# Sharing seven PSUM banks between score maxima and exponentials by a fixed table, in an attention and mixture-of-experts block

### Which function is being tuned?

```python
Q = (x @ Wq.T + bq).reshape(b, t, HQ, HD).transpose(0, 2, 1, 3)
K = (x @ Wk.T + bk).reshape(b, t, HKV, HD).transpose(0, 2, 1, 3)
V = (x @ Wv.T + bv).reshape(b, t, HKV, HD).transpose(0, 2, 1, 3)
Q, K = _rope(Q, K)
K = jnp.repeat(K, G, axis=1)
V = jnp.repeat(V, G, axis=1)
scores = jnp.einsum('bhqd,bhkd->bhqk', Q, K) / np.sqrt(HD).astype(np.float32)
w = jax.nn.softmax(scores, axis=-1)
attn = jnp.einsum('bhqk,bhkd->bhqd', w, V)
```

### What was edited?

Seven banks become one tensor `shared`; the table `STEP_TILES` gives each maximum and exponential of a step its bank, in the order of use, and a tile waits for the last reader of its bank. In each step one of the two maximum pairs is taken as two single banks, so that 8 reductions of a period become 12. PE's order is written out for each of the four steps, and ACT saves the transposed maxima one exponential later. The last two groups, which mostly have no maxima beside them, use four banks for exponentials and put all four scores ahead of the values. Core of the diff:

```diff
+        TURN_AT = (1, G - 1)
+        BOTH = tuple(range(HALVES))
+        STEP_TILES = (
+            (("exp", 0, 1), ("exp", 1, 4), ("max", 0, BOTH, 2), ("exp", 2, 0), ("exp", 3, 5),
+             ("max", 1, (0,), 1), ("max", 1, (1,), 4)),
+            (("exp", 0, 6), ("exp", 1, 0), ("exp", 2, 2), ("max", 0, (1,), 3), ("max", 0, (0,), 4), ("exp", 3, 1),
+             ("shift", None, 6), ("max", 1, BOTH, 2)),
+            (("exp", 0, 5), ("max", 0, BOTH, 0), ("exp", 1, 6), ("exp", 2, 4), ("max", 1, (0,), 3), ("exp", 3, 4),
+             ("max", 1, (1,), 6)),
+            (("exp", 0, 2), ("exp", 1, 1), ("exp", 2, 5), ("max", 0, (1,), 0), ("exp", 3, 4), ("max", 0, (0,), 3),
+             ("max", 1, BOTH, 5)),
+        )
...
+            def take_max(g, j, i, halves=BOTH):
+                key = "max", g, j, i, halves
+                dve.wait_ge(slot_filled, slot_no_of[key] + 1)
+                nc.vector.tensor_reduce(negmax[:, g % 2, halves[0]:halves[-1] + 1, i, j],
+                                        shared[:, bank_of[key]:bank_of[key] + len(halves), :], AX_X, ALU.max,
                                         negate=True).then_inc(slot_taken, 1)
...
+            def bank_free(key):
+                for kind, n in sorted(banks_before[key].items()):
+                    pe.wait_ge(slot_taken if kind == "max" else tile_taken, n + 1)
...
+            def step_0(g):
+                shift_rows_in(g)
+                exp_scores(g, 0, 0)
+                exp_scores(g, 0, 1)
+                max_scores(g + 1, TB - 1, 0)
+                exp_scores(g, 0, 2)
+                if g > 0:
+                    values(g - 1, TB - 1)
+                exp_scores(g, 0, 3)
+                max_scores(g + 1, TB - 1, 1, (0,))
+                max_scores(g + 1, TB - 1, 1, (1,))
+            def step_1(g):
+                pe.wait_ge(qk_in[(g + 2) % SLOTS], 32 * HALVES * ((g + 2 + SLOTS - 1) // SLOTS))
+                exp_scores(g, 1, 0)
+                exp_scores(g, 1, 1)
+                exp_scores(g, 1, 2)
+                max_scores(g + 2, 0, 0, (1,))
+                values(g, 0)
+                max_scores(g + 2, 0, 0, (0,))
+                exp_scores(g, 1, 3)
+                turn_shift(g + 1)
+                max_scores(g + 2, 0, 1)
+            def step_2(g):
+                exp_scores(g, 2, 0)
+                max_scores(g + 2, 1, 0)
+                exp_scores(g, 2, 1)
+                exp_scores(g, 2, 2)
+                values(g, 1)
+                max_scores(g + 2, 1, 1, (0,))
+                exp_scores(g, 2, 3)
+                max_scores(g + 2, 1, 1, (1,))
+            def step_3(g):
+                exp_scores(g, 3, 0)
+                exp_scores(g, 3, 1)
+                exp_scores(g, 3, 2)
+                max_scores(g + 2, 2, 0, (1,))
+                exp_scores(g, 3, 3)
+                max_scores(g + 2, 2, 0, (0,))
+                values(g, 2)
+                max_scores(g + 2, 2, 1)
```

More of the change, by code:

```diff
@@ L69, in sem @@
             return ctx.enter_context(nc.semaphore(name))
[L73 to L77, removed]
+        shared = ctx.enter_context(nc.psum_tensor("shared", [P, 7, 512], F32))
+        o_bank = ctx.enter_context(nc.psum_tensor("o_bank", [P, 512], F32))[:]
+        bank = [shared[:, i, :] for i in range(6)] + [o_bank, shared[:, 6, :]]
+        last_bank = bank[7]
+        LAST_EXP_BANKS = (3, 4, 5, 6)
         B_TILES = -(-(HKV + HQ) * HD // P)
@@ L296, in adaln_attention_moe_kernel, with placed_in, next_slot, next_tile @@
         AHEAD = TB - 1
-        TURN_AT = (1, 2)
-        slot_no_of, tile_no_of = {}, {}
-        def next_slot(key):
+        TURN_AT = (1, G - 1)
[10 more added lines that the diff above has]
+        )
+        slot_no_of, tile_no_of = {}, {}
+        bank_of, banks_before, last_in = {}, {}, {}
+        def placed_in(key, kind, n, to):
+            bank_of[key] = to[0]
+            banks_before[key] = {}
+            for k in to:
+                if k in last_in:
+                    earlier, m = last_in[k]
+                    banks_before[key][earlier] = max(m, banks_before[key].get(earlier, -1))
+                last_in[k] = (kind, n)
+        def next_slot(key, *to):
             slot_no_of[key] = len(slot_no_of)
-        def next_tile(key):
+            placed_in(key, "max", slot_no_of[key], to)
+        def next_tile(key, to):
             tile_no_of[key] = len(tile_no_of)
+            placed_in(key, "exp", tile_no_of[key], (to,))
         def maxima_of(g, j):
@@ L313, in adaln_attention_moe_kernel @@
             for i in range(PAIRS):
-                next_slot(("max", n // TB, n % TB, i))
+                next_slot(("max", n // TB, n % TB, i, BOTH), 2 * i, 2 * i + 1)
+        last_tiles = 0
         for g in range(NG):
@@ L317, in adaln_attention_moe_kernel @@
                 if maxima_of(g, j)[0] < NG:
-                    for i in range(PAIRS):
-                        next_slot(("max", *maxima_of(g, j), i))
+                    for kind, i, *rest in STEP_TILES[j]:
+                        if kind == "max":
+                            halves, to = rest
+                            next_slot(("max", *maxima_of(g, j), i, halves), *range(to, to + len(halves)))
+                        else:
+                            next_tile(("exp", g, j, i) if kind == "exp" else ("shift", g + 1), rest[0])
+                    continue
                 for i in range(G):
-                    next_tile(("exp", g, j, i))
-                    if (j, i) == TURN_AT and g + 1 < NG:
-                        next_tile(("shift", g + 1))
+                    next_tile(("exp", g, j, i), LAST_EXP_BANKS[last_tiles % 4])
+                    last_tiles += 1
                 if j == 1 and g == 2 * (SENT + 1):
[L325 to L337, removed]
+                    next_slot(("out", SENT), 0)
+                    next_tile(("shift", g + 1), LAST_EXP_BANKS[last_tiles % 4])
+                    last_tiles += 1
+        next_slot(("out", NG // 2 - 1), 6)
         def exps_taken_to(g, j):
@@ L765, in save_shift @@
                 nc.scalar.copy(shift_rows[:, g % 2, :],
-                               tile_bank[tile_no_of["shift", g]][0:PARTS * G * TB, 0:P]).then_inc(tile_taken, 1)
+                               shared[0:PARTS * G * TB, bank_of["shift", g], 0:P]).then_inc(tile_taken, 1)
             def save_o(pair):
@@ L781, in _ @@
                             act.wait_ge(pv_done, TB * g + j - 1)
-                        nc.scalar.activation(probs[:, j % 2, i, :], tile_bank[n][:], ACT.Exp,
+                        nc.scalar.activation(probs[:, j % 2, i, :], shared[:, bank_of["exp", g, j, i], :], ACT.Exp,
                                              scale=SCALE).then_inc(tile_taken, 1)
@@ L919, in _ @@
             nc.vector.tensor_copy(qx[:, 0, 0, :].bitcast(F32R), bank[PLACE_BANK[0]][:]).then_inc(first_q_in, 1)
[L921 to L924, removed]
+            def take_max(g, j, i, halves=BOTH):
[3 more added lines that the diff above has]
+                                        shared[:, bank_of[key]:bank_of[key] + len(halves), :], AX_X, ALU.max,
                                         negate=True).then_inc(slot_taken, 1)
             def split_max(g):
-                dve.wait_ge(slot_taken, slot_no_of["max", g, TB - 1, PAIRS - 1] + 1)
+                if g == 0:
+                    dve.wait_ge(slot_taken, slot_no_of["max", 0, TB - 1, PAIRS - 1, BOTH] + 1)
+                else:
+                    dve.wait_ge(slot_taken, slot_no_of["max", g, TB - 1, 1, (1,)] + 1)
                 if g == 1:
@@ L961, in period @@
             def period(g):
[L963 to L973, removed]
+                take_max(g + 1, TB - 1, 0)
+                take_max(g + 1, TB - 1, 1, (0,))
+                take_max(g + 1, TB - 1, 1, (1,))
+                split_max(g + 1)
+                if g + 2 < NG:
+                    take_max(g + 2, 0, 0, (1,))
+                    take_max(g + 2, 0, 0, (0,))
+                    take_max(g + 2, 0, 1)
+                if g == 2 * (SENT + 1):
+                    norm(SENT, bank[bank_of["out", SENT]])
+                if g % 2 == 0 and 0 < g // 2 - 1 <= SENT:
+                    dve.wait_ge(den_in, 32 * (g // 2 - 1))
+                    nc.vector.reciprocal(den[:], den[:]).then_inc(rec_done, 1)
+                if g + 2 < NG:
+                    take_max(g + 2, 1, 0)
+                    take_max(g + 2, 1, 1, (0,))
+                    take_max(g + 2, 1, 1, (1,))
+                    take_max(g + 2, 2, 0, (1,))
+                    take_max(g + 2, 2, 0, (0,))
+                    take_max(g + 2, 2, 1)
             for g in range(NG - 1):
@@ L1306, in second_batch, with max_scores @@
                     mod_rows(1, [piece - 12])
[L1308 to L1315, removed]
+            def bank_free(key):
+                for kind, n in sorted(banks_before[key].items()):
+                    pe.wait_ge(slot_taken if kind == "max" else tile_taken, n + 1)
```

(50 more changed lines are left out.)

### What did one profiled run look like?

How to read it: one execution, slowest core, us unless ns; L and a number is a source line. 1 busy time by engine, 2 the same in 40 slices (tenths; PEclk the granted TensorE clock), 3 DMA queues, 4 the chain that set the end, 5 groups by cost and what they waited for, 6 DMA issues and landing times.

```text
span 301.4 us, 4713 instructions
## 1 busy us (share of the span) xinstructions
PE 281.3 (93%) x1689; PEld 147.9 (49%) x1689; DVE 212.9 (71%) x339; ACT 168.1 (56%) x333; POOL 109.9 (36%) x127
## 2 busy tenths in 40 slices
PE   7999899999989999999999999999995899999990
PEld 3544333334333443333443333344474789999980
DVE  7678989998989999999899999816785033222321
ACT  1144257888778787788787797786525111111100
POOL 6129700658267999302002002003056422333221
PEclk9999999999999999999999999999999999999998
DMA  6923640256995746547638625519106294111110
GB/s 206 323 65 98 208 108 24 72 125 265 320 259 168 226 157 222 147 133 245 193 98 244 195 68 188 160 29 352 60 0 214 66 294 157 42 31 37 35 35 23
DMA packets 29232, 44.39 MB, mean 147 GB/s; under 512 B 5589, under 2 KB 19189, under 8 KB 29082
## 3 DMA queue, kind: packets, MB, share of 16 engines
q1 hardware_dynamic: 26602, 36.10, 38.2%
q0 software_dynamic: 2608, 8.01, 8.6%
HBM read 31.52 MB, written 11.94 MB: 144 GB/s over the span
## 4 chain that ended last, share of the span: by engine, by line
PE 78%; DVE 9%; DMA 4%; issue 3%; ACT 2%; POOL 1%; SPq 0%; POOLq 0%; DVEq 0%
PE bank L1328 21%; PE bank L1356 19%; PE max_pair L1315 10%; PE bank L1615 8%; PE max_pair L1600 8%; DVE sb_negmax L924 4%; DMA sb_experts<-wmod_in 2%; ACT sb_probs L782 2%; PE max_pair L1372 1%; PE bank L1237 1%; DMA routed_scratch<-sb_experts,sb_slot_i 1%; DMA sb_qx<-sb_shift_rows 1%; PE bank L1334 1%; PE bank L1214 1%; PE max_pair L1183 1%
## 5 line engine op out<-in xcount | busy, mean ns | idle before, releaser
L924 DVE TENSOR_REDUCE sb_negmax<-max_pair 128x2 f32<-128x1024 f32 x128 | 150.6, 1220 | 14.3 <-PE max_pair L1315 13.7
L782 ACT ACTIVATE sb_probs<-bank 128x512 f32<-128x512 f32 x250 | 130.3, 604 | 25.7 <-PE bank L1328 25.7
L1328 PE MATMUL bank<-sb_qx,sb_kx 64*128 64x512 f32 x250 | 87.2, 467 | 1.7 <-ACT sb_probs L782 0.9
L1356 PE MATMUL bank<-sb_probs,sb_vx 128*18 128x512 f32 x512 | 67.4, 598 | 0.7 <-ACT sb_probs L782 0.3
L1328 PEld LDWEIGHTS bank<-sb_qx,sb_kx 64*128 64x128 f32 x250 | 36.1, 184 | 64.8 <-ACT sb_probs L782 57.3
L1315 PE MATMUL max_pair<-sb_kx,sb_qx 62*128 62x512 f32 x256 | 56.2, 426 | 1.6 <-DVE sb_negmax L924 1.4
L832 ACT ACTIVATE sb_late<-max_pair 128x512 f32<-128x512 f32 x16 | 9.6, 597 | 44.9 <-PE max_pair L1600 44.9
L586 POOL TENSOR_TENSOR sb_experts<-sb_attn 64x512 f32<-64x512 f32 x6 | 7.7, 1290 | 73.5 <-DMA sb_attn<-rec_scratch 73.4
L1315 PEld LDWEIGHTS max_pair<-sb_kx,sb_qx 62*128 62x128 f32 x256 | 25.5, 185 | 12.5 <-DVE sb_negmax L924 8.5
L1600 PE MATMUL max_pair<-sb_attn,sb_experts 128*128 128x128 f32 x256 | 29.8, 275 | 0.6 <-DVE sb_attn L1137 0.6
L1600 PEld LDWEIGHTS max_pair<-sb_attn,sb_experts 128*128 128x128 f32 x256 | 29.5, 192 | 1.0 <-issue 0.7
(11 more groups left out here) (196 smaller groups left out, 250.3 us busy)
## 6 DMA issues: line engine op xcount, KB each, us to landing
sb_experts<-w_in SPq DMA_DIRECT2D x16, 1024.0 KB, 5.7
sb_qx<-qx_scratch SPq DMA_DIRECT2D x30, 128.0 KB, 3.9
qx_scratch<-sb_experts POOLq DMA_DIRECT2D x2, 1024.0 KB, 4.9
sb_kx<-kx_scratch SPq DMA_DIRECT2D x30, 64.0 KB, 3.5
qx_scratch<-sb_experts POOLq DMA_DIRECT2D x3, 512.0 KB, 4.5
o_scratch<-sb_o_sbuf SPq DMA_DIRECT2D x6, 256.0 KB, 2.1
routed_scratch<-sb_experts POOLq DMA_DIRECT2D x4, 260.0 KB, 4.4
sb_probs<-routed_scratch SPq DMA_DIRECT2D x8, 130.0 KB, 2.5
```

The source lines that it names most:

```text
L782: nc.scalar.activation(probs[:, j % 2, i, :], tile_bank[n][:], ACT.Exp, scale=SCALE).then_inc(tile_taken, 1)
L924: nc.vector.tensor_reduce(negmax[:, g % 2, :, i, j], max_pair[n % 2][:], AX_X, ALU.max, negate=True).then_inc(slot_taken, 1)
L1328: nc.tensor.matmul(tile_bank[n][:], kx[rows_h, g % SLOTS, j * P:(j + 1) * P].bitcast(F32R), qx[rows_h, g % SLOTS, i // HALVES, :].bitcast( ...
L1356: last = nc.tensor.matmul(o_bank[32 * i:32 * i + WIDE, :], vx[:, at:at + WIDE], probs[:, j % 2, i, :], start=(j == 0 and g % 2 == 0), stop ...
```

### How fast was the old version?

| what | value |
| --- | --- |
| median of three runs | 302.94 us (302.26 to 304.56) |
| profiled execution, its own time | 303.22 us |
| its span | 301.4 us |
| PE busy | 281.3 us (93%) |
| DVE busy | 212.9 us (71%) |
| ACT busy | 168.1 us (56%) |
| 128 reductions for maxima, DVE | 150.6 us busy, 14.3 us idle just before them |
| 250 exponentials, ACT | 130.3 us busy, 25.7 us idle just before them |

### Faster or slower?

Faster: a run takes 0.95% less time than it did.

The changed kernel took 301.35 us (median of 14 runs), the kernel before 304.01 us in 14 runs beside it. The medians differ by 2.7 us; the ratio is 0.9905, with a 95% interval of 0.988 to 0.9931. One of the 14 runs, 337.48 us at a mean granted clock of 0.752, was in a slow state and is not in the ratio. The profiled execution has a span of 297.6 us against 301.4.

What follows compares the result with a forecast made beforehand. DVE was taken as the bound: about 0.7 us of waits a period removed, 0.48 us of cuts added, about 0.2 us net, some 3 us over 14 periods; half to two thirds expected, so 301.2 us, range 298.0 to 305.5.

Steps and rivals of the forecast that it cites:

- DVE is nearest to its limit: Attention stage: in a period of 10.74 us DVE's reductions take 9.48 us, maxima split 0.34, reciprocal about 0.25, waits 0.67.
- its waits are what can be won: Attention periods: the change can take away DVE's waiting for PE's maxima, about 0.7 us a period.
- the forecast's terms for DVE's work: DVE in one attention period: eight two-bank reductions 9.48 us, split of the maxima 0.34 us, reciprocal about 0.25 us.
- The forecast of 0.1 us or a little more off each period: Attention periods: about 0.2 us less each with every wait gone, some 3 us over 14; half to two thirds expected.
- The bank cut in two: DVE's maxima: four of eight reductions cut, 0.65 us a single bank against 1.19 for two; 0.12 us a cut, 0.48 a period.
- The fourth score behind the values: PE's order in a step: the fourth score stands behind the values (1.05 us), so ACT has waited 0.54 us.
- further off: ACT in a step: further from its limit than DVE, four exponentials taking 2.06 us after a wait of 0.54 us.
- The other side: PE stops for a bank the slower reader holds; DVE keeps its waits, pays 0.48 us: about 309 us; slower by over 1%: 0.22.

### Why the number held, and which step of the reasoning failed

**The time.** The forecast was 301.2 us, a gain of 1.7 us on the 302.94 us known then, all of it out of the periods of the attention stage. Measured were 301.35 us against 304.01 us, a gain of 2.7 us, ratio 0.9905. The number held, but by luck: the limit that it was worked out from was not the one that held the kernel, and part of the gain lies outside the periods.

**Main cause.** Before, three banks held exponentials in turn, and that made a loop between PE and ACT. ACT's exponential of a score 3 (0.60 us) frees a bank. After a hand-over of 0.05 us PE writes score 2 of the next step into it (0.42 us), does the values (0.99 us), and only then writes the next score 3, on which ACT starts 0.53 us later. That adds up to 2.59 us, the length of three steps in four in the trace; the fourth, in which PE also transposes the maxima, takes 2.8 to 3.0 us. With the exponentials shortened by 0.22 us and all of PE's and DVE's work left in, the steps read fell by 0.12 to 0.22 us, the period from 10.67 to 9.99 us and the time by 8.4 us (295.34 against 303.78 us).

The change takes this loop apart by writing more scores ahead of the values: PE's waits for ACT's banks ahead of those scores fell from 34.3 to 3.7 us in 90 us. This order pays only when banks come free sooner. On fixed banks with whole pairs it took 314.14 us (period 11.34 us); with the cuts added 306.28 us (10.85 us); with the shared table as well 301.35 us (10.53 us, against 10.67 us before). So the measured gain is what is left when a loss of some 10 us by the order is set against 7.9 us from single-bank releases and 4.9 us from sharing. The shared table under the old order was not tried, so what sharing is worth without the new order stays open.

**The step that failed: "DVE is nearest to its limit", and its waits are what can be won.** With every reduction of the kernel before taken over half of its columns, DVE's busy time for reductions in 90 us fell from 81.3 to 43.9 us, and the period stayed at 10.67 us. DVE's 0.67 us of waits a period were a symptom of the loop, not the margin of a bound. The floor that follows from the forecast's terms for DVE's work (9.48 + 0.34 + 0.25, about 10.1 us a period) is real: with short exponentials the period came down to 9.99 us, with eight reductions in 9.57 us. But it was not what held the kernel. The forecast of 0.1 us or a little more off each period is close to the 0.15 us measured only because the new order and the waits that remain happen to stop at 10.53 us.

**The bank cut in two was over-priced.** It was put at 0.12 us a cut, 0.48 us a period (0.65 us twice less 1.19 us is 0.11). In the changed kernel a single bank takes 0.63 us of DVE's time and a pair 1.18 us, so 0.08 us a cut, 0.32 us a period. And most of that is off the path: with DVE's reductions halved in the changed kernel too, the period falls only by about 0.1 us.

**The fourth score behind the values was seen, and read too weakly.** The forecast noted that ACT waits 0.54 us in each step because score 3 stands behind the values, and put ACT aside as "further off", since four exponentials take only 2.06 us of 2.6. The loop runs through one exponential, not four, so ACT's share of busy time says nothing of it.

**The other side, PE stopping at a bank that the slower reader still holds,** was put at 309 us. It is what happens without the shared table and the cuts: 314.14 us, with 20.6 us of waits for DVE's banks and 19.7 us for ACT's in 90 us. In the changed kernel it is still there: PE's waits for banks that DVE reads rose from 1.0 to 25.9 us. What sets its 10.53 us, DVE's releases, ACT's or PE's own work, stays open.

**Outside the periods.** Of the 3.8 us between the two profiled spans, 0.26 us stand at the first split of the maxima inside the periods, 0.80 us come in the thirteen periods up to the last split, and 0.99 us from there to the first scaled rows of the next stage. The new end put alone into the kernel before brought no measurable gain (ratio 1.0019, 0.998 to 1.0059), so its share stays open below about 0.6 us. Another 1.4 us come later, in the last scatter of routed rows: 3.60 us before, 2.21 us after. This is not one odd execution. The two profiled kernels with the shared table, the changed one and the one with DVE's reductions halved, both show 2.21 us; the six without it, the changed order on fixed banks among them, show 3.32 to 3.79 us. The forecast had no such term, and why this transfer lands sooner stays open.

### What carries over to other kernels?

When every engine is busy for 80 to 100% of a stage and the period is longer than the work of ACT or DVE, look for the loop: follow one buffer from its release round to the next release, across engines, and add up the pieces; here they made 2.59 us where ACT's work was 2.06 and DVE's 2.36. A wait on the busiest helper engine isn't a margin until a run that lightens that engine shortens the period. A new order of issue can need a new way of handing out buffers: here the order without it cost 10 us, and with single-bank releases and shared banks it gained 2.7.

### What did the hardware show that was not expected?

A busy share of 19.93 us of 20 for PE hid waiting: with the same matmuls the period fell by 6%, from 10.67 to 9.99 us, when only ACT's instructions became shorter. The chain that ended last hid it as well: from 131 to 173 us of the kernel before it names PE for all but 0.3%.

A tiny DVE instruction on 16 columns, the subtraction or the cast of the split, takes 0.17 us as a rule and sometimes over a microsecond. Timeline of the kernel after, POOL and DVE:

```profile
65.58 1.27 POOL L588 TENSOR_TENSOR sb_experts<-sb_experts 128x512 f32<-128x512 f32 x1 [1.51 <-DMA sb_experts<-sb_experts]
65.61 1.27 DVE L963 TENSOR_TENSOR sb_negparts<-sb_negmax,sb_negparts 128x16 f32<-128x16 f32 x1
```

The DVE subtraction starts 0.03 us after a POOL instruction and ends 0.03 us after it; a cast at 108.67 us took 1.03 us and also ended with a POOL instruction. From this subtraction to the next are 11.95 us (65.61 to 77.56 us), where the later periods took 10.26 to 10.90 us; how much of that the subtraction alone makes isn't shown. The Trainium skill, on the page "SBUF — State Buffer", section "SBUF: two separate sides", states that a DVE instruction with two SBUF inputs and a GpSimd instruction that reads SBUF take one port pair in turn, and that the later one waits out the whole of the earlier. The subtraction has two SBUF inputs, and these rows agree with it. Which period it meets differs from trace to trace (in the kernel before with halved reductions a subtraction took 1.24 us at 183.58 us); how much of the spread of the times it makes isn't shown.
